# Gathering the target rows beside the matrix build, pairs in seven of eight rounds, message sums inside the eighth

## The edit

All rows of `tab_h` are gathered on GpSimd while the matrices are built, eight gathers to a buffer (`hrow`, five slots), and SyncE stores each buffer to a new DRAM tensor `rows_h` in the order of the cells, between the stores of the matrix chunks. `cdst` and `crow` are made after the first 40 of 125 chunks. In the rounds ScalarE loads a pair's rows with one plain DMA (eight slots in place of six). GpSimd's part of the rounds is the scatters alone. The 228 pairs end with the seventh round: 120 in the five count rounds (115 before), 108 in the first two rounds with weights (113 in three before). The message sums are laced between the blocks of the eighth round, and the bias and ELU behind them come before the sums of that round are copied; the layer normalisation that lay inside the sums before now follows the round. The load of the messages moves from the SyncE to the ScalarE queue.

```diff
-    LAG = 5
+    XR = 8
+    GT = 8
+    GS = 5
...
-    upto = [min(min(i, COUNTS) * 23 // 25 + max(i - COUNTS, 0) * 38 // 25, NPAIR) for i in range((ROUNDS + LAYERS) * NJ + 1)]
+    upto = [min(min(i, COUNTS) * 24 // 25 + max(i - COUNTS, 0) * 54 // 25, NPAIR) for i in range((ROUNDS + LAYERS) * NJ + 1)]
...
+    SUMS = [range(j * 2 * GTURNS // NJ, (j + 1) * 2 * GTURNS // NJ) for j in range(NJ)]
+
+    SPREAD = [min(50 + n * 4 // 3, NG - 1) for n in range(G2 // GT)]
...
         @sync
+            def spread_rows(n):
+                sp.wait_ge(h_landed[n % GS], 16 * GT * (n // GS) + 16 * GT)
+                sp.dma_start(hview[:, GT * n:GT * n + GT, :], hrow[:, n % GS]).then_inc(h_spread[n % GS], 16)
...
+            for k in range(NG):
+                r, c, h = k // CH, k % CH, k % 2
+                sp.wait_ge(a_copied, k + 3)
...
+                for n, after in enumerate(SPREAD):
+                    if after == k:
+                        spread_rows(n)
...
         @gpsimd
+            pool.wait_ge(cells_ready, 1)
+            for n in range(G2 // GT):
+                if n >= GS:
+                    pool.wait_ge(h_spread[n % GS], 16 * (n // GS))
+                for t in range(GT):
+                    g = GT * n + t
+                    nc.gpsimd.indirect_dma_start(
+                        out=hrow[:, n % GS, t, :], out_offset=None, in_=tab_h,
+                        in_offset=bass.IndirectOffsetOnAxis(ap=cdst[:, g:g + 1], axis=0),
+                    ).then_inc(h_landed[n % GS], 16)
             for b in range(NPAIR):
-                if b >= XS:
-                    pool.wait_ge(x_turned, b - XS + 1)
-                for u in range(2):
-                    nc.gpsimd.indirect_dma_start(
-                        out=xrow[:, b % XS, u, :], out_offset=None, in_=tab_h,
...
-                if b >= LAG:
-                    send(b - LAG)
+                send(b)
...
         @tensor, blocks(k)
+                    if k == ROUNDS + LAYERS - 1:
+                        for q in SUMS[j]:
+                            message_sums(q)
...
         @scalar
+            def load_rows(b):
+                act.dma_start(xrow[:, b % XR], hview[:, 2 * b:2 * b + 2, :]).then_inc(x_landed[b % XR], 16)
...
+                if b + XR < NPAIR:
+                    load_rows(b + XR)
...
                 if k == 0:
                     act.wait_ge(edges_ready, 2)
+                    for n in range(GS):
+                        act.wait_ge(h_spread[n], 16 * len(range(n, G2 // GT, GS)))
+                    for b in range(XR):
+                        load_rows(b)
...
+                    if k == LAYERS - 1:
+                        load_messages()
+                        unary([(tmpB, tmpA, ACT.Exp)])
...
         @vector
+                EARLY = 4
+                for i0, i1 in ((0, EARLY), (EARLY, NJ // 2)):
+                    if i0:
+                        dve.wait_ge(pay2_loaded, 16)
+                        CP(cdst[:], pay2[:, :, 0])
+                        CP(crow[:], pay2[:, :, 1])
+                        signal(cells_ready)
...
+                if l == LAYERS - 1:
+                    CP(row2[:], pay[:, :, 2])
+                    link(V.memset(wb[2 * D:P, 0:KS ** 3 * D], 0.0))
...
+                    dve.wait_ge(gsum_done, 1)
+                    TT(h64[:], PS[0:NP, GSUM0 * BANK:GSUM0 * BANK + NJ * H].rearrange("p (j f) -> p j f", f=H),
+                       bcn(st[:, RC, :], H), ALU.mult)
+                    signal(sums_read)
+                    TT(h64[:], h64[:], bias_of(b2), ALU.add)
+                    elu(h64[:])
                 dve.wait_ge(dense_done, ROUNDS + l + 1)
```

More of the change, by code:

```diff
@@ L69, in gnn_kernel @@
     XS = 6
-    LAG = 5
+    XR = 8
+    GT = 8
+    GS = 5
+    assert G2 % GT == 0
     ZPIECE = 2048
@@ L81, in gnn_kernel @@
     COUNTS = ROUNDS * NJ
-    upto = [min(min(i, COUNTS) * 23 // 25 + max(i - COUNTS, 0) * 38 // 25, NPAIR) for i in range((ROUNDS + LAYERS) * NJ + 1)]
+    upto = [min(min(i, COUNTS) * 24 // 25 + max(i - COUNTS, 0) * 54 // 25, NPAIR) for i in range((ROUNDS + LAYERS) * NJ + 1)]
     LACE = [range(a, b) for a, b in zip(upto, upto[1:])]
-    assert upto[-1] == NPAIR and E < 2 ** 16
+    assert upto[-1 - NJ] == NPAIR and E < 2 ** 16
+    SUMS = [range(j * 2 * GTURNS // NJ, (j + 1) * 2 * GTURNS // NJ) for j in range(NJ)]
+    SPREAD = [min(50 + n * 4 // 3, NG - 1) for n in range(G2 // GT)]
     TG = 8
@@ L102, in gnn_kernel @@
         rows_cell = nc.dram_tensor("rows_cell", (P * G2 + T, PD), F32).ap()
+        rows_h = nc.dram_tensor("rows_h", (P * G2, H), F32).ap()
         msgs = nc.dram_tensor("msgs", (P * (G + G2), H), F32).ap()
@@ L172, in gnn_kernel @@
         X1 = X0 + 2 * P + XS * 2 * H
-        xrow = arena[:, X1:X1 + XS * 2 * H].rearrange("p (s u f) -> p s u f", s=XS, u=2)
+        xrow = arena[:, X1:X1 + XR * 2 * H].rearrange("p (s u f) -> p s u f", s=XR, u=2)
         msum = arena[:, 0:4 * U * H].rearrange("p (s u f) -> p s u f", s=4, u=U)
         mhot = arena[:, X1:X1 + 2 * B * NP].rearrange("p (b u q) -> p b u q", b=2, u=B)
-        assert max(X1 + 2 * B * NP, X1 + XS * 2 * H) <= U * 8 * H and 4 * U * H <= X0
+        assert max(X1 + 2 * B * NP, X1 + XR * 2 * H) <= U * 8 * H and 4 * U * H <= X0
         Y0 = NOH * (HW + 2 * (NG + 1)) + 44
@@ L181, in gnn_kernel @@
         sides2 = arena[:, Y1 + G2 * 3:Y1 + G2 * 7].rearrange("p (g q) -> p g q", q=4)
+        Y2 = Y1 + G2 * 7
+        hrow = arena[:, Y2:Y2 + GS * GT * H].rearrange("p (s t f) -> p s t f", s=GS, t=GT)
+        assert Y2 + GS * GT * H <= U * 8 * H + 2 * N
+        hview = rows_h.rearrange("(p g) f -> p g f", p=P)
         hats = arena[:, 9 * G:24 * G].rearrange("p (c g k) -> p c g k", c=3, k=KS)
@@ L275, in gnn_kernel @@
         h_ready, h_stored = sem("h_ready"), sem("h_stored")
-        x_landed = [sem(f"x_landed{n}") for n in range(XS)]
+        cells_ready = sem("cells_ready")
+        h_landed, h_spread = ([sem(f"{a}{n}") for n in range(GS)] for a in ("h_landed", "h_spread"))
+        sums_read = sem("sums_read")
+        x_landed = [sem(f"x_landed{n}") for n in range(XR)]
         x_turned, x_copied = sem("x_turned"), sem("x_copied")
@@ L418, in _ @@
                 sp.dma_start(node_rows(tab_h)[p0:p1], h64[p0:p1]).then_inc(h_stored, 16)
-            def store_chunk(r, c, h, copied):
-                sp.wait_ge(a_copied, copied)
+            def spread_rows(n):
[4 more added lines that the diff above has]
+                sp.wait_ge(a_copied, k + 3)
                 for v, to in enumerate((adj, adjw)):
                     for p0, p1 in ((0, 112), (112, NP)):
-                        sp.dma_start(to[bass.ds(r, 1), p0:p1, CW * c:CW * c + CW].squeeze(0),
+                        sp.dma_start(to[r, p0:p1, CW * c:CW * c + CW],
                                      astage[v][p0:p1, h, 0:CW]).then_inc(a_stored[h], 16)
[L427 to L431, removed]
+                for n, after in enumerate(SPREAD):
+                    if after == k:
+                        spread_rows(n)
             for h in range(2):
@@ L448, in _ @@
                     sp.dma_start(wring[m % RING][p0:p1], adjw[m % NJ, p0:p1]).then_inc(a_loaded[m % RING], 16)
[L451 to L457, removed]
             sp.wait_ge(table_built, 1)
@@ L558, in _ @@
             pool.wait_ge(h_stored, 32)
-            pool.wait_ge(edges_ready, 2)
+            pool.wait_ge(cells_ready, 1)
[8 more added lines that the diff above has]
+                    ).then_inc(h_landed[n % GS], 16)
             pool.wait_ge(msgs_zeroed, 16 * (G * H // ZPIECE))
             for b in range(NPAIR):
-                if b >= XS:
-                    pool.wait_ge(x_turned, b - XS + 1)
-                for u in range(2):
-                    nc.gpsimd.indirect_dma_start(
-                        out=xrow[:, b % XS, u, :], out_offset=None, in_=tab_h,
-                        in_offset=bass.IndirectOffsetOnAxis(ap=cdst[:, 2 * b + u:2 * b + u + 1], axis=0),
-                    ).then_inc(x_landed[b % XS], 16)
-                if b >= LAG:
-                    send(b - LAG)
-            for b in range(NPAIR - LAG, NPAIR):
                 send(b)
@@ L722, in turn_rows @@
             def turn_rows(b):
-                pe.wait_ge(x_landed[b % XS], 32 * (b // XS) + 32)
+                pe.wait_ge(x_landed[b % XR], 16 * (b // XR) + 16)
                 if b >= 2:
@@ L727, in turn_rows @@
                 c = (2 + b % 2) * BANK
-                pe.transpose(PS[:, c:c + P], xrow[:, b % XS].rearrange("p u f -> p (u f)"),
+                pe.transpose(PS[:, c:c + P], xrow[:, b % XR].rearrange("p u f -> p (u f)"),
                              ident[:, :]).then_inc(x_turned, 1)
@@ L780, in layer_round @@
                 pe.wait_ge(x_copied, min(done + 1, NPAIR))
+                if l == LAYERS - 1:
+                    pe.wait_ge(sums_read, 1)
                 for j in range(NJ):
@@ L821, in hat_sums, with message_sums @@
```

(54 more changed lines are left out.)

## The program it belongs to

```python
h = relu(layernorm(x)); x = x + L0(h)      # 1 sum over edges, weights from degrees
h = relu(layernorm(x)); x = x + L1(h)      # 4 sums over edges, unweighted
h = relu(layernorm(x)); x = x + L2(h)      # 3 gated layers, sums weighted by edge_weight
h = relu(layernorm(x))
# L3:
h1 = elu(spline_conv(ones, basis, idx, stn1_w))          # [N, 64]
z = einsum('ni,kio->nko', h1, stn2_w)                    # K = 125 knots
msg[e] = sum_s basis[e, s] * z[col[e], idx[e, s]]        # 8 knots per edge
h2 = elu(segment_sum(msg, row) / deg + b2)
t = elu(h2 @ stn3_w + b3) @ stn4_w + b4                  # [N, 3]
new_pseudo = clip(pseudo + t[col] - t[row], 0, 1)        # then the last spline_conv, on h
```

## Baseline

| what | value |
|---|---|
| time, median of 3 runs (lowest to highest) | 4940.76 us (4933.31 to 4944.83) |
| profiled execution | 4917.18 us, its span 4915.5 us |
| busy: TensorE, VectorE, ScalarE, GpSimd | 2985.9, 3122.1, 1104.2, 2633.8 us |
| gathers of `tab_h` (L565, GpSimd) | 456, first start 2099.8, last 3349.0 us; 443.6 us busy |
| scatters to `msgs` (L554, GpSimd) | 456, 450.6 us busy |
| cell weights (L981, ScalarE) | 912 copies of 400 ns |
| product of a pair by the basis (L1397, VectorE) | 228 of 1225 ns |
| sum over knots of a pair (L1403, VectorE) | 228 of 1942 ns |
| first gather of `tab_t` (L578) | 3697.6 us |
| TensorE's transposes waiting for gathered rows, 2740 to 3300 us | 166.6 us in 59 waits |

### One profiled run, no edit

The page is one execution under the profiler, slowest core; times in us unless marked ns, Lnnn a source line. Parts: engine busy times, 40 slices in busy tenths (PEclk is TensorE's granted clock), DMA queues, the critical chain, the costliest instruction groups (busy, mean ns, idle before and its releaser), DMA issues. The chain is left out here.

```text
span 4915.5 us, 68454 instructions
## 1 busy us (share of the span) xinstructions
PE 2985.9 (61%) x15973; PEld 1996.2 (41%) x15974; DVE 3122.1 (64%) x5505; ACT 1104.2 (22%) x1869; POOL 2633.8 (54%) x2557
## 2 busy tenths in 40 slices
PE   2444094657888888756666565566874778723333
PEld 2222094555655665512222121214862555522333
DVE  7999978666666666666666656565332444366666
ACT  0000000001111111188888323231001333300000
POOL 1477878777300000066777676672006777267776
PEclk9555555778999999998999777676556787755555
DMA  3000003001222222286776888793203787623333
GB/s 157 2 4 4 3 3 51 2 2 47 72 62 64 61 61 61 69 201 170 184 185 178 217 202 209 168 237 78 61 24 106 242 255 245 209 80 92 94 94 88
DMA packets 205984, 533.64 MB, mean 109 GB/s; under 512 B 99068, under 2 KB 115327, under 8 KB 181765
## 3 DMA queue, kind: packets, MB, share of 16 engines
q1 hardware_dynamic: 116248, 428.53, 31.0%
q0 software_dynamic: 87696, 89.40, 9.0%
q10 hardware_dynamic: 1872, 13.63, 0.7%
HBM read 309.02 MB, written 222.31 MB: 108 GB/s over the span
## 5 line engine op out<-in xcount | busy, mean ns | idle before, releaser
L565 POOL DMA_INDIRECT arena<-tab_h,cdst x456 | 443.6, 973 | 947.1 <-issue 942.9
L703 PE MATMUL PS<-arena 128*125 x4032 | 654.5, 306 | 67.0 <-issue 29.7
L578 POOL DMA_INDIRECT basis<-tab_t,row x416 | 401.8, 966 | 457.9 <-DMA tab_t<-t 331.4
L703 PEld LDWEIGHTS PS<-arena 128*125 x4032 | 511.0, 137 | 201.2 <-issue 195.2
L554 POOL DMA_INDIRECT msgs<-arena,crow x456 | 450.6, 988 | 233.6 <-issue 131.6
L593 POOL DMA_INDIRECT arena<-tab_z,row x416 | 451.4, 1085 | 219.9 <-issue 126.4
L532 POOL DMA_INDIRECT rows_dram<-acc,early x392 | 441.3, 1126 | 200.6 <-issue 123.4
L1397 DVE TENSOR_TENSOR arena<-PS,basis 128x1024 f32<-128x1024 f32 x228 | 279.3, 1225 | 386.6 <-PE PS L740 384.9
L541 POOL DMA_INDIRECT rows_cell<-wide,early x392 | 424.1, 1082 | 124.0 <-issue 124.0
L1403 DVE TENSOR_REDUCE arena<-arena 128x128 f32<-128x1024 f32 x228 | 442.9, 1942 | 7.8
L851 PE MATMUL PS<-wb 128*125 128x32 f32 x832 | 195.7, 398 | 392.8 <-DVEq L1575 392.8
(11 more groups left out here) (263 smaller groups left out, 5008.4 us busy)
## 6 DMA issues: line engine op xcount, KB each, us to landing
tab_z<-arena SPq DMA_DIRECT2D x100, 1120.0 KB
arena<-adjw SPq DMA_DIRECT2D x37, 1367.2 KB
hT<-adj SPq DMA_DIRECT2D x63, 683.6 KB
wide<-adj SPq DMA_DIRECT2D x62, 683.6 KB
adjw<-acc SPq DMA_DIRECT2D x125, 273.4 KB
wide<-adjw SPq DMA_DIRECT2D x19, 1367.2 KB
hT<-adjw SPq DMA_DIRECT2D x19, 1367.2 KB
adj<-acc SPq DMA_DIRECT2D x125, 136.7 KB
```

The lines of the kernel that those rows point to most:

```text
L565: nc.gpsimd.indirect_dma_start(out=xrow[:, b % XS, u, :], out_offset=None, in_=tab_h, in_offset=bass.IndirectOffsetOnAxis(ap=cdst[:, 2 * b ...
L578: nc.gpsimd.indirect_dma_start(out=trow[:, g, :], out_offset=None, in_=tab_t, in_offset=bass.IndirectOffsetOnAxis(ap=row2[:, g:g + 1], axi ...
L703: mm = pe.matmul(PS[0:NP, at:at + HW], asrc[:, bass.ds(slot * (4 * LW) + l * LW, NP)], ahot[:, bass.ds(slot * (2 * HW) + n * HW, HW)], sta ...
```

## Measured

Faster: a run takes 3.4% less time than it did.

The changed kernel takes 4762.31 us (median of 4 runs, 4757.8 to 4777.01) against 4937.03 us for the kernel before (4 runs): a ratio of 0.9658, 95% interval 0.9638 to 0.9677, or 175 us less. The profiled execution took 4757.8 us, its span is 4756.0 us. With the three experiments the kernel before was measured again, at 4931.25 us (8 runs, 4923.96 to 4938.72); their ratios are to that.

A forecast was written before the change was run, and what follows sets the result against it. It took GpSimd as nearly full in the rounds, ScalarE as full in count rounds and TensorE as bounding the sums at half clock; 4941 - 160 + 5 + 10 + 5 gave about 4800 us, range 4735 to 4865 us.

The forecast's parts named there:

- The gathers fit beside the matrix build: Matrix build: 456 gathers at 1.27 us need about 580 us of roughly 600 left on GpSimd; plus 5 us charged.
- The count rounds are bound by ScalarE: Count rounds: ScalarE, busy 170.5 of 200 us, stays the limit; five more pairs and 120 DMA issues add 10 us.
- GpSimd sets the pace of the rounds with weights: Weight rounds before the change: GpSimd, busy 137.3 of 205 us plus 0.3 us issue per DMA, is nearly full.
- Rounds six and seven stay at 205 us each: 54 pairs instead of 38: VectorE about 170 us, gates some 35 us; no gain, perhaps plus 5 us in all.
- Round eight with sums and head: End of the rounds: without pairs, sums joined with blocks, 552 us before becomes 390 us, minus 160.
- The term of 240 to 295 us: Round eight: TensorE's time for sums (about 200 us) joined with 25 dense blocks of 1.7 to 2.8 us, at half clock.
- The 120 us in series: Round eight to head: message part, gates, normalisation and head add about 120 us in series.
- The other way round: Build slowed over a fifth by gathers and stores, count rounds stretched by ScalarE's DMA issues: about 4990 us; slower given 0.04.

## Looking back

### Why the prediction was right, and where it was off

**Main cause: the message sums run beside the blocks of round eight, which are bound by something else.** With the sums put behind the 25th block, and nothing else changed, the kernel took 4894.35 us against 4762.31 us, so the lacing is worth 132 us. The whole change brought 175 us against the kernel before (4937.03 us), 169 us against the same kernel measured with the experiments (4931.25 us). By themselves the blocks need 140 us and more with the DMA engines 96% busy and TensorE busy for 66 of 140 us; by themselves the sums need 225 us with TensorE busy for 200 us and the DMA engines at 21%. Laced they take 240 us in place of 368 us. Part of this is a higher clock: TensorE's busy time fell from 265.7 to 213.1 us as the granted clock went from 0.54 and 0.51 to 0.68. An estimate from these numbers (266 us of work, at the 89% that TensorE was busy when laced, would take some 300 us) gives about 55 of the 128 us to the clock and about 70 to the overlap; no run separates the two.

**The early gathers are what makes room for it.** The changed kernel with the gathers back in the rounds took 4956.75 us, 0.5% slower than the kernel before (1.0029 to 1.0072): its round eight is just as short, but rounds six and seven take 304.7 and 301.4 us in place of 222.1 and 227.7 us, and the count rounds 684 in place of 643 us. So the place of the gathers is worth 194 us once the pairs are packed into seven rounds. The early gathers with the pairs spread over eight rounds as before and the sums last gave 4865.02 us, 66 us less than before, of which 11 us are memsets and a copy taken out of the way from the head to the next gathers; packing the pairs into seven rounds on top costs 29 us (4894.35), as rounds six and seven grow by 20 and 21 us and the count rounds by 9, and what follows them shrinks by 24 only; lacing the sums then wins 132 us. The three steps in a row: -66, +29, -132, together -169.

The steps of the prediction:

- *The gathers fit beside the matrix build for 5 us.* Right in size. The last matmul of the build started at 2083.8 us in place of 2083.4 us, and round one 5.0 us later (2105.5 against 2100.5). So the build paid nothing, and the 5 us lie between the build and round one: 22 to 23 us from that matmul to the round in the three kernels with early gathers, 16 to 17 us in the two without. There VectorE waits for the last stores of the matrices to land; they are issued at 2089.5 in place of 2086.0 us, between SyncE's stores of gathered rows, and VectorE goes on at 2094.8 in place of 2088.7 us. GpSimd had no record in 1500 to 2080 us before; after, it is busy there for 396 of 580 us, and TensorE's share does not move (473 us, 474 us before).
- *The count rounds are bound by ScalarE, plus 10 us.* The limit was right: 122 casts of 2797 ns fill 341 of 600 us, and TensorE's weight loads wait 246.5 us for them. The term measured 3 us (643.4 against 640.6). With early gathers and the old 115 pairs the count rounds took 634.1 us: taking the gathers out gave back 6.5 us, the row loads on ScalarE included, which the prediction had not counted, and the five pairs on top cost 9.3 us, as it had priced them. The row loads cost ScalarE little although each issue takes about 0.33 us of its queue, 40 us for 120: issues run beside its work, as one at 2112.30 us lies inside a cast from 2110.49 to 2113.29 us.
- *GpSimd sets the pace of the rounds with weights.* Half the story, and the step whose reading failed. GpSimd was about 96% taken (136.3 us busy and 42 us of issue in 185 us), but the DMA engines were at 0.99 and 0.98 in the block parts of rounds six and seven. The prediction averaged over a stretch as long as a round, in which the gates have almost no DMA (in the kernel before 0.07 from 3150 to 3181 us), and so saw 0.87 only and did not name the second limit. With the gathers taken out and the pairs left in eight rounds, GpSimd was busy 41% of the time in place of 74%, and those rounds became 17.5 and 13.1 us shorter and no more. The reading put no error into the sum, because no gain was counted there.
- *Rounds six and seven stay at 205 us each, plus 5 in all.* They took 220.7 and 219.4 us before and 222.1 and 227.7 us after, plus 10 in all. The level of 205 us was a misread boundary: windows of 205 us had been laid over rounds of 220 us. The reason given, VectorE's 3.1 us for each of 54 pairs, is one of two near limits: VectorE is busy 168.5 of 185 us and the DMA engines are full. Which of the two ends the rounds was not tried.
- *Round eight with sums and head: 552 us before, 390 after, minus 160.* The round began at 3181 us, not at 3145, so before it was 516.4 us; after it was 343.6 us. Both levels were too high, by 36 and by 46 us, and the difference came out at 173 us for 160; that the two errors nearly cancel is luck. The term of 240 to 295 us for TensorE's shared work was priced at half clock, "less at a higher one"; its own parts, about 200 us of sums and 25 blocks of 1.7 to 2.8 us, add up to 243 to 270 us, so the sum does not give its top. It measured 240 us at a granted clock of 0.68. At the lower clock it would by the estimate above have been some 300 us, so the low end was met through the clock and not through the price. The 120 us in series measured 99 us (3443 to 3542). Of the 173 us, 11 are the shorter way from the head to the first gather of `tab_t`, a term that the sum lacked.
- *The other way round, about 4990 us, by gathers and stores that slow the build and by ScalarE's DMA issues.* It did not come about, except that the last stores of the matrices came late for 5 us. VectorE's one-hots did get longer beside the gathers (L1374 from 386 to 410 ns, L1379 from 313 to 337 ns in 1300 to 2080 us), but VectorE had room: it was busy 380 of 580 us before and 400 after, TensorE 474 and 473.

On that last risk the Trainium skill, "SBUF — State Buffer", section "Who interferes with whom", says that VectorE and GpSimd share a pair of ports as an exclusive lock, and that DMAs issued from GpSimd can be starved of descriptors while VectorE runs in a two-port mode. The trace does not show it on GpSimd's side here: the gathers' mean is 953 ns beside the one-hots and was 973 ns in the rounds before. No run shows in which mode the one-hots ran, nor why they got longer.

The Trainium skill, "DMA: Bandwidth & Descriptors", section "SWDGE vs HWDGE vs iDMA", says that descriptors made by GpSimd and those of plain DMAs feed different internal queues of each DMA engine, which takes turns between them; so moving the row loads from gathers to plain DMAs would not make them immune to full engines. No run here shows the turns themselves, but the trace agrees that plain loads still come late: TensorE waits for rows in rounds six and seven, and the median row load lands 6.2 us after its issue. Waits of the changed kernel in 2765 to 2950 us (engine and line waited for, us in total, times, longest):

```profile
PEld PS L738 <- DMA arena<-rows_h: 37.7, 12, 6.4
...
PE PS L738 <- DMA arena<-rows_h: 25.3, 11, 5.5
```

### What to carry to other kernels

Lace two stages when each fills a different resource by itself: here blocks at 96% of the DMA engines and sums at 89% of TensorE took 240 us together and 368 us apart, in part because TensorE was granted a higher clock in the mix. The step that frees an engine can bring little alone (early gathers and the smaller edits: 66 us) and still carry the whole (without it the kernel is 194 us slower), because its worth is the room that it gives to the next step; so try such steps together before one is dropped. Read the limits of a stage in windows that leave out its epilogue: averages over whole rounds hid that the DMA engines were full beside GpSimd (0.87 over 205 us, 0.98 to 0.99 over the 185 us of blocks).

### What was not expected of the hardware

The same matmuls of the message sums ran faster when laced with other work. These are the groups of the changed kernel in round eight (3204 to 3440 us):

```profile
L849 PE MATMUL PS<-arena 128*125 128x64 f32 x818 | 146.7, 350 | 26.7 <-DVE arena L1639 20.4 <-issue 6.1
```

With the sums behind the blocks they are (3348 to 3573 us):

```profile
L849 PE MATMUL PS<-arena 128*125 128x64 f32 x832 | 198.8, 419 | 25.2 <-issue 23.8 <-DVE arena L1639 1.0
```

The granted clock is 0.51 in the second stretch, in effect the lower level of 1.2 GHz throughout, though TensorE is busy for 200 of 225 us; the blocks ahead of it had run at 0.54 with TensorE 47% busy. Laced, the mean is 0.68, a mixture of 1.2 and 2.4 GHz, with TensorE 89% busy; the 39 us just ahead of it (3165 to 3204) were at 0.50 too. The mean matmul fell from 419 to 350 ns, some 50 us of TensorE's busy time over the sums. It holds over all five kernels: in the three whose sums run alone (the kernel before, the sums behind the last block, the early gathers with eight passes) the granted clock is 0.50 to 0.51, and in the two that lace them it is 0.68 and 0.71 (350 and 343 ns). Why the higher level was granted there and not to the sums alone was not tried.
